# Modulation, turned weights and turned contexts inside the pairs of a four-layer transformer kernel

### What does this kernel compute?

```python
# each layer: modulation rows from the condition (silu in layers 0 to 2)
mod = silu(cond) @ w_ada + b_ada              # 9, 6, 6 and 6 rows of 256
h = layernorm(x) * (1 + scale) + shift        # before attention and MLP
x = x + gate * (attention(h) @ w_o + b_o)     # layer 3 has no gate
# layer 0, cross attention
scores = q @ k.T / 4
top_s, top_i = top_k(scores, 16)
o = softmax(top_s) @ v[top_i]
# layer 3: all weights are stored turned
qkv = h @ qkv_w.T
k, v = context @ k_w.T, context @ v_w.T       # the same context in every layer
# layer 1 normalises the context first; layers 0, 2 and 3 use it as it is
```

### Which lines change?

- Only layer 0's modulation (5 chunks, `EARLY`) is made before the pairs. The other 9 chunks and the 22 groups of turned weights become steps of the first pairs of layer 0 (mch, mo, mtn, me; grp, go), each with two small buffers, and take their turn in the four PSUM banks. Only chunks that hold gates are stored in DRAM.
- The adding of 1 to the scale rows moves into ScalarE's copy; the copy of turned weights moves from VectorE to ScalarE.
- The setup's common semaphore goes; the arena grows from 96 to 114 rows of 256. Loads are put in another order, x comes in eight parts, and the 13 bias loads go to ScalarE's queue.
- Layer 0 stores each turned context in DRAM, and layers 2 and 3 load it in place of turning it.
- The mask of the top 16 is made by a comparison on GpSimd in place of a second exponential on ScalarE.
- Orders of all engines are new, with six spans in place of four.

```diff
+SPANS = (1, PAIRS, 2 * PAIRS, 3 * PAIRS, N - 2)
...
+CHUNKS = [(0, c) for c in range(5)] + [(l, c) for l in (1, 2, 3) for c in range(3)]
+EARLY = 5
...
+    if kind in ("ctx", "ctx_turn", "ch"):
+
+        return l < 2
+    if kind == "cst":
+        return l == 0
+    if kind == "cld":
+        return l >= 2
...
-        arena = sb("arena", [P, 96 * C])
+        arena = sb("arena", [P, 114 * C])
...
+            def chunk_made(n):
+
+                wait(sp, *chunk_step("mo", n))
+                l, c = CHUNKS[n]
+                w = C if n == 4 else 512
+                if n in GATED:
+                    at = MOD0[l] * C + 512 * c
+                    sp.dma_start(mods_dram[:, at:at + w], mrow[:, n % 2, 0:w]).then_inc(s_modst[n % 2], 16)
+                if n + 2 < len(CHUNKS):
+                    load_mbias(n + 2)
+
+            sp.dma_start(cond[:, 0, :], dram["cond_1024"]).then_inc(s_cond, 16)
             sp.dma_start(const[:, :], dram["tables"]).then_inc(s_const, 16)
...
+            load_ada(0)
+            load_mbias(0)
+            load_x(0)
+            load_mbias(1)
+            load_ada(1)
+            load_part(0, "q")
+            load_part(0, "k")
+            load_part(0, "v")
+            load_x(1)
+            for n in range(2, EARLY):
+                load_ada(n)
+            for name in ("so", "xq", "xk", "xv", "xo"):
                 load_part(0, name)
...
+            for g in range(2):
+                sp.dma_start(cin[:, g, :, :], pair(dram["ctx_1024"][2 * g:2 * g + 2, :, :])).then_inc(s_ctx[g], 16)
+            for j in range(2, PAIRS):
+                load_x(j)
+            for n in range(2):
+                load_piece(n)
+            for n in range(EARLY):
+                chunk_made(n)
+            wait(sp, *chunk_step("mch", EARLY - 1))
             load_w1(0)
             load_w2(0)
             load_b2(0)
...
-            sp.wait_ge(s_mturned, len(MCHUNKS))
-            sp.sem_inc(s_setup, 1)
...
+                elif kind == "cst":
+                    wait(sp, "ch", g, X)
+                    sp.dma_start(cT_dram[j], cT[:, g % 2, :, :, :]).then_inc(s_cst[g % 2], 16)
+                elif kind == "cld":
+                    for made in ("k", "v"):
+                        wait(sp, made, g - 2, X)
+                    sp.wait_ge(s_cst[g % 2], 16 * (PAIRS // 2))
+                    sp.dma_start(cT[:, g % 2, :, :, :], cT_dram[j]).then_inc(s_cld[g % 2], 16)
...
                 elif kind == "mask":
-                    wait(pool, "le", g, a, i)
+
+                    wait(pool, "rest", g, a, i)
                     wait(pool, "xe", g, a, i)
                     r = i % R
                     p = prob[:, r, :, :].rearrange("p h t -> p (h t)")
                     rest = left[:, r % 2, :, :].rearrange("p h t -> p (h t)")
-                    nc.gpsimd.tensor_tensor(p, p, rest, ALU.subtract).then_inc(s["mask"], 1)
+                    nc.gpsimd.tensor_scalar(rest, rest, NEG, None, ALU.is_le).then_inc(s_taken, 1)
+                    pool.wait_ge(s_taken, NTH["mask", g, a, i])
+                    nc.gpsimd.tensor_tensor(p, p, rest, ALU.mult).then_inc(s["mask"], 1)
...
-                elif kind == "le":
-                    r = i % R
-                    wait(act, "rest", g, a, i)
-                    for h in range(HG):
-                        ins = nc.scalar.activation(left[:, r % 2, h, :], left[:, r % 2, h, :], ACT.Exp,
-                                                   bias=negm[:, r, h:h + 1], scale=SCALE)
-                    ins.then_inc(s["le"], 1)
...
-            for n in range(6):
-                group_out(n)
-            for n in range(len(MCHUNKS)):
-                chunk_out(n)
-            for n in range(6, len(GROUPS)):
-                group_out(n)
-            dve.wait_ge(s_mturned, len(MCHUNKS))
-            for row in SCALE_ROWS:
-                nc.vector.tensor_scalar(modT[:, row:row + 2, :], modT[:, row:row + 2, :], 1.0, None, ALU.add)\
-                    .then_inc(s_scale1, 1)
-            dve.wait_ge(s_x, 64)
-            dve.wait_ge(s_setup, 1)
             dve.wait_ge(s_zero, 5)
...
+                elif kind == "mo":
+                    n = chunk_no(j, i)
+                    w = C if n == 4 else 512
+                    wait(dve, "mch", g, M, i)
+                    dve.wait_ge(s_mbias[n % 2], 16 * (n // 2 + 1))
+                    if n >= 2:
+
+                        wait(dve, *chunk_step("mtn", n - 2))
+                        if mod_stored(n - 2):
+                            dve.wait_ge(s_modst[n % 2], 16 * mod_stored(n - 2))
+                    nc.vector.tensor_tensor(mrow[:, n % 2, 0:w], work_bank(("mch", g, M, i))[0:B, 0:w], mbias[:, n % 2, 0:w],
+                                            ALU.add).then_inc(s["mo"], 1)
...
                     if a == X and kind != "q":
-                        wait(pe, "ch", g, X)
-                        src = cT
+                        if l < 2:
+                            wait(pe, "ch", g, X)
+                        else:
+                            pe.wait_ge(s_cld[g % 2], 16 * ((g - 2 * PAIRS) // 2 + 1))
+                        src = cT[:, g % 2, :, :, :]
```

More of the change, by code:

```diff
@@ L109 @@
[L109 to L112, removed]
+        """mo.M5+1 c.S2+1 c.S3+1 c.X0+0 rest.X0+0 c.X1+0 rest.X1+0 c.X2+0 rest.X2+0 c.X3+0 mo.M6+1 rest.X3+0
@@ L149, with chunk_no, chunk_step, group_no @@
 FIRST, LAST = -4, N + 4
+CHUNKS = [(0, c) for c in range(5)] + [(l, c) for l in (1, 2, 3) for c in range(3)]
+EARLY = 5
+MOD_CHUNK0 = (0, 5, 8, 11)
+LN_CHUNK0 = 11
+GATED = {MOD_CHUNK0[l] + m // 2 for l in range(LAYERS) for m in LAYER[l]["gate"] if m is not None}
+N_LN, N_ATTN, N_W1, N_W2 = 6, 8, 4, 4
+N_GROUPS = N_LN + N_ATTN + N_W1 + N_W2
+GROUP_PAIR = 3
+N_LOADS = 17
+def chunk_no(j, i):
+    n = i if i < EARLY else EARLY + 2 * j + i - EARLY
+    return n if (j == 0 if i < EARLY else n < len(CHUNKS)) else None
+def chunk_step(kind, n):
+    return (kind, 0, M, n) if n < EARLY else (kind, (n - EARLY) // 2, M, EARLY + (n - EARLY) % 2)
+def group_no(j, i):
+    n = 5 * (j - GROUP_PAIR) + i
+    return n if j >= GROUP_PAIR and n < N_GROUPS else None
+def group_step(kind, n):
+    return (kind, GROUP_PAIR + n // 5, M, n % 5)
+def loads_of_group(n):
+    if n < N_LN + N_ATTN + N_W1:
+        return [6 + n // 2]
+    return [15, 16]
+def load_last(n):
+    return chunk_step("mch", EARLY + n) if n < 6 else group_step("grp", min(2 * (n - 6) + 1, N_GROUPS - 1))
 def applies(kind, l, a, i, j):
@@ L155, in applies @@
     topk = cfg["topk"] and a == X
-    if kind in ("rest", "xe", "le", "mask"):
+    if kind in ("rest", "xe", "mask"):
         return topk
@@ L167, in applies @@
         return cfg["bias"] or a == M
+    if kind in ("mch", "mo", "mtn", "me", "st", "ldm"):
+        n = chunk_no(j, i) if l == 0 else None
+        if kind == "ldm":
+            return n is not None and EARLY <= n < EARLY + 6
+        return n is not None and (kind != "st" or n >= EARLY)
+    if kind in ("grp", "go", "tst", "ldg"):
+        n = group_no(j, i) if l == 0 else None
+        if kind == "ldg":
+            return n is not None and n % 2 == 1 and 8 + n // 2 < N_LOADS
+        return n is not None and (kind != "tst" or n >= N_LN)
+    if kind in ("ctx", "ctx_turn", "ch"):
[4 more added lines that the diff above has]
+        return l >= 2
     if kind == "gate":
@@ L247, in build @@
         cond = sb("cond", [B, 2, C])
+        one = sb("one", [P, 1])
         condT = sb("condT", [P, 2, KC, B])
@@ L284, in build @@
         outT = part(2 * C, "p (r t) -> p r t", r=R)
+        act_a = part(2 * C, "p (b n) -> p b n", b=2)
+        hid = part(8 * C, "p (f n) -> p f n", f=FC)
+        turned = part(4 * C, "p (b n) -> p b n", b=2)
+        lnT = part(4 * C, "p (c n) -> p c n", c=KC)
+        mrow = part(4 * C, "p (b n) -> p b n", b=2)[0:B, :, :]
+        mbias = part(4 * C, "p (b n) -> p b n", b=2)[0:B, :, :]
+        at_raw = taken[0]
+        pieces = part(8 * C, "p (b n) -> p b n", b=2)
+        taken[0] = at_raw
         kT = part(2 * C, "p (c s t) -> p c s t", c=KC, s=2)
@@ L311, in build @@
         s_brow = sem("s_brow")
-        s_ada = [sem(f"s_ada{l}") for l in range(3)]
-        s_rawln = sem("s_rawln")
-        s_rawattn = sem("s_rawattn")
-        s_raww1 = sem("s_raww1")
-        s_raww2 = sem("s_raww2")
-        s_mbias = sem("s_mbias")
-        s_modst = [sem(f"s_modst{i}") for i in range(2)]
-        s_w3st = [sem(f"s_w3st{i}") for i in range(len(turned))]
-        s_x = sem("s_x")
+        s_ada = [sem(f"s_ada{n}") for n in range(EARLY)]
+        s_x = [sem(f"s_x{j}") for j in range(PAIRS)]
         s_half = sem("s_half")
@@ L330, in build @@
         s_bTs = sem("s_bTs")
-        s_grp = sem("s_grp")
-        s_grpout = sem("s_grpout")
-        s_mchunk = sem("s_mchunk")
-        s_mchout = sem("s_mchout")
-        s_mturn = sem("s_mturn")
-        s_mturned = sem("s_mturned")
-        s_setup = sem("s_setup")
```

(178 more changed lines are left out.)

334 lines of the change are left out of this document (141 added, 193 removed), and 4 rows, old and new, of the table ORDER.

### What did one profiled run look like?

One profiled execution on the slowest core, in us unless ns is written; L12 is line 12 of the kernel. 1 busy time (PEld: TensorE's weight loads), 2 busy tenths in 40 slices (PEclk: granted clock), 3 DMA queues, 4 the chain that ended last, 5 costly groups with the idle time before them and its releaser, 6 DMA issues.

```text
span 1864.2 us, 39543 instructions
## 1 busy us (share of the span) xinstructions
PE 1712.9 (92%) x14027; PEld 1398.5 (75%) x14027; DVE 1405.2 (75%) x4050; ACT 1100.2 (59%) x2465; POOL 388.6 (21%) x450
## 2 busy tenths in 40 slices
PE   3766799899989899999999999999999999999997
PEld 1245577777777778888888888888888888888876
DVE  1247999999999987777777766676677888888862
ACT  0025788779778766555566555555655555555553
POOL 0012232323232231122222111111111211111110
PEclk8868999999999999999999999999999999999999
DMA  9510000000001101000011011000001010000000
GB/s 314 167 70 24 24 13 18 18 18 13 18 7 56 33 21 63 18 18 14 17 38 35 26 49 41 18 15 10 30 18 35 27 40 13 12 12 13 2 12 12
DMA packets 53464, 65.54 MB, mean 35 GB/s; under 512 B 3324, under 2 KB 49384, under 8 KB 52744
## 3 DMA queue, kind: packets, MB, share of 16 engines
q1 hardware_dynamic: 53272, 63.02, 10.7%
HBM read 56.27 MB, written 6.73 MB: 34 GB/s over the span
## 4 chain that ended last, share of the span: by engine, by line
PE 78%; DVE 8%; issue 5%; ACT 4%; SPq 2%; POOL 2%; DMA 1%; ACTq 0%; DVEq 0%; POOLq 0%
PE bank L1163 14%; PE bank L1123 11%; PE bank L1174 10%; PE bank L1092 10%; PE bank L1112 7%; PE bank L1133 7%; PE bank L1089 5%; PE bank L1153 5%; PE bank L1140 3%; PE bank L1064 2%; POOL arena L609 1%; PE bank L1145 1%; DVE arena L861 1%; DVE arena L848 1%; DVE mx L928 1%
## 5 line engine op out<-in xcount | busy, mean ns | idle before, releaser
L928 DVE TENSOR_REDUCE mx<-bank 128x4 f32<-128x512 f32 x448 | 305.3, 682 | 78.2 <-PE bank L1112 76.4
L736 ACT ACTIVATE arena<-bank 128x512 f32<-128x512 f32 x448 | 249.7, 599 | 179.3 <-PE bank L1123 176.8
L932 DVE TENSOR_TENSOR arena<-bank,mx 128x512 f32<-128x512 f32 x448 | 309.8, 691 | 15.5
L1123 PE MATMUL bank<-const,arena 128*128 128x128 f32 x2048 | 286.3, 279 | 30.2 <-POOL arena L609 12.1
L1163 PE MATMUL bank<-arena,wm 128*128 128x256 f32 x1280 | 304.1, 382 | 1.7 <-ACT arena L665 1.7
L1123 PEld LDWEIGHTS bank<-const,arena 128*128 128x128 f32 x2048 | 234.6, 142 | 77.6 <-issue 42.1
L1163 PEld LDWEIGHTS bank<-arena,wm 128*128 128x128 f32 x1280 | 233.7, 190 | 36.5 <-issue 8.1
L1092 PE MATMUL bank<-arena,wa 128*128 128x256 f32 x1024 | 246.6, 385 | 1.8 <-ACT arena L665 1.8
L1174 PE MATMUL bank<-wm,arena 128*128 128x256 f32 x1024 | 234.4, 382 | 2.2 <-DVE arena L966 1.1
L1174 PEld LDWEIGHTS bank<-wm,arena 128*128 128x128 f32 x1024 | 190.1, 190 | 36.5 <-issue 7.6
L1092 PEld LDWEIGHTS bank<-arena,wa 128*128 128x128 f32 x1024 | 188.8, 193 | 27.9 <-issue 4.6
(11 more groups left out here) (90 smaller groups left out, 2431.5 us busy)
## 6 DMA issues: line engine op xcount, KB each, us to landing
arena<-mods_dram SPq DMA_DIRECT2D x56, 256.0 KB, 3.4
arena<-in_ctx_dram SPq DMA_DIRECT2D x32, 256.0 KB, 2.7
arena<-in_L_xcond_w_ada_dram SPq DMA_DIRECT2D x1, 2304.0 KB, 10.1
xr<-in_x_dram SPq DMA_DIRECT2D x4, 512.0 KB, 7.6
wm<-in_L_xcond_w_m_dram SPq DMA_DIRECT2D x1, 2048.0 KB, 8.0
wa_dram<-arena SPq DMA_DIRECT2D x8, 256.0 KB, 8.6
w_dram<-arena SPq DMA_DIRECT2D x8, 256.0 KB, 2.1
wm<-in_L_xcond_W_mlp_dram SPq DMA_DIRECT2D x2, 1024.0 KB, 5.2
```

The source lines that it names most:

```text
L736: nc.scalar.activation(p, src[:, :], ACT.Exp, scale=SCALE).then_inc(s["e"], 1)
L928: link(nc.vector.tensor_reduce(mx[:, r, :], sc, AX.X, ALU.max))
L932: nc.vector.tensor_tensor(prob[:, r, :, :], sc, mx[:, r, :].unsqueeze(2).to_broadcast([P, HG, T]), ALU.subtract).then_inc(s["c"], 1)
L1123: ins = turn(dst[:, h * T:(h + 1) * T], prob[:, r, h, :], ident)
```

### How long did it take before?

| what | value |
|---|---|
| time, median of 3 (lowest, highest) | 1867.78 us (1864.97, 1869.17) |
| profiled execution: its time, its span | 1865.95 us, 1864.2 us |
| TensorE (PE) busy | 1712.9 us, 92% |
| VectorE (DVE) busy | 1405.2 us, 75% |
| ScalarE (ACT) busy | 1100.2 us, 59% |
| GpSimd (POOL) busy | 388.6 us, 21% |
| chain that ended last | PE 78%, DVE 8%, issue 5%, ACT 4% |

### What did the forecast say?

The prediction took setup to precede all attention, VectorE to bound layer 0 until 687 us, and TensorE the rest. Start -65, layer 0 +12, contexts -17, clock and orders -17 from 1867.8 gave 1781; predicted 1780 us, range 1748 to 1812.

### What happened to the run time?

New time over old: 0.964, so faster.

The kernel after took 1798.64 us (median, 1797.09 to 1800.55), beside 1866.38 us for the kernel before: a ratio of 0.964, 95% interval [0.9626, 0.9654], 68 us less. The prediction of 1780 us lay 19 us under it.

What follows compares the result with a forecast made beforehand.

Steps and rivals of the forecast that it cites:

- The start: Before the first pair: first turn at about 40 us in place of 105.86, after a wait for biases; minus 65 us.
- Layer 0: VectorE-bound layer taking the rest of the setup and nine more bias additions: TensorE work fits its idle time; plus 12 us.
- warmer work and fuller ramp and tail: Setup work at clock 0.77 moves to a warm stretch, new orders may fill ramp and tail; minus 17 us for both.
- The 49 us: TensorE work moved into layer 0: nine chunks 21 us, turned weights 24 us, small turns some 4 us.
- the 96%: TensorE's expected busy share in layer 0 with the moved work, beside VectorE at 93%.
- The contexts: Layers 2 and 3, TensorE-bound: 64 turns at 0.273 us no longer made; minus 17 us.
- The comparison: Top-16 mask: ScalarE loses 256 exponentials of 0.398 us, not the limit; GpSimd gains work within capacity; no term in the sum.
- strongest way to the other side: Layer 0: GpSimd lengthens the top-16 chain by 83 us, VectorE waits for buffers; about 1875 us; slower given 0.03.
- The step that failed: New orders of all engines: expected only to perhaps fill ramp and tail, within minus 17 us shared with warmer setup work.
- the new orders may fill some of the ramp and tail: Kernel's ramp and tail: a possible gain, priced with the warmer setup work at minus 17 us together.
- The sum: Whole kernel: 1867.8 - 65 + 12 - 17 - 17 = 1781 us.

### Why was the prediction right in direction and 19 us too low?

**The start.** I expected the first pair to begin at about 40 us in place of 105.86, since the third row of biases would be requested only behind some thirty transfers. It began at 37.41 us, and VectorE did wait 10.22 us for those biases. That is 68.4 us for an expected 65, and it is the main cause of the measured 68 us: with the first pair held back to 106.25 us by 54 chained fills on GpSimd, and all else as in the kernel after, the time was 1867.88 us, 1.0015 [1.0, 1.0031] times the kernel before. All the rest that the change brought, good and bad, cancels out to nothing that can be measured in the median. (The profiled execution of that run, the fastest of ten, had a span of 1859.7 us, 4.5 us under the kernel before's.)

**Layer 0.** I charged 12 us for the moved chunks and turned weights and gave back 17 us for warmer work and fuller ramp and tail; the prediction didn't divide the 17, and I set all of it against layer 0 here. Layer 0, with all ahead of it, ended 75.1 us earlier, so everything beside the start came to minus 6.7 us; I had minus 5. That the two are so near is partly luck, as the parts are others than I had. The stretch from the first turn to the first search for the largest scores gave 10.3 us, and the rest of layer 0 took 3.6 us more, where I had charged 12. Here is that first stretch in the kernel before, in the kernel after, and in the kernel after with its start held back (columns: stretch, length, busy time of PE, PEld, DVE, ACT and POOL, granted clock, DMA share, GB/s):

```profile
105.90:162.00 56.10, 43.35 (x269) 32.58 (x269) 24.89 (x54) 22.79 (x48) 5.16 (x8) 0.72 0.08 23
```

```profile
37.40:83.20 45.80, 39.45 (x284) 27.09 (x285) 29.38 (x62) 21.67 (x51) 11.10 (x14) 0.96 0.51 163
```

```profile
106.00:153.40 47.40, 40.90 (x284) 28.11 (x285) 29.48 (x62) 21.80 (x51) 11.06 (x14) 0.92 0.22 65
```

The granted clock was 0.72 before and 0.96 after. With the start held back, TensorE had been idle for 69.82 us just before, and the stretch still took 47.4 us, at 0.92; so most of the 10.3 us doesn't hang on an early start. Whether it is the new orders or the clock that goes with them isn't separated by any run. TensorE fitted the moved work in where VectorE set the pace, 492.95 us of 546.4 in place of 477.03 of 547. The 49 us that I added up for the moved work, as duration times count, was too much: in the trace it makes 34.5 us of busy time (17.0 for the chunks, 13.5 for the turned weights, 4.0 for the small turns), and TensorE was busy for 90% of the stretch and not for the 96% that I had.

**The contexts.** I took minus 17 us for turning them once. With the contexts turned in every layer again the kernel took 1816.18 us, 17.5 us more. The size was right by luck: I had reckoned it as busy time of TensorE alone, and in the profiled executions, whose spans differ by 20.5 us, TensorE's busy time changed by 11 us only and its idle time by 9. One matrix product of a turn lasts 273 ns in the trace, but they overlap: 92 of them before made 13.8 us of busy time, 0.15 us each. Duration times count isn't what an engine gives back.

**The comparison.** I counted it as free, off the path. Put alone into the kernel before, it cost 0.44% [0.26%, 0.63%], of which 4.7 us showed in layer 0. What grew there is waiting: TensorE waited for GpSimd's mask for 17.6 us in place of 12.1, and VectorE for TensorE's row sums for 13.5 us in place of 8.8. So the strongest way to the other side that I named (a longer top-16 chain that costs 83 us) had the right sign and mechanism and was far too large.

GpSimd's work also made single operations of VectorE longer. The residual's addition, of two SBUF inputs, took 424 ns at least and up to 1500 ns; in some 515 us of layer 0 each addition that began during the mask's last step on GpSimd, itself of two inputs, ended 278 to 284 ns behind that step's end: 9 additions in the kernel before and 15 with the comparison added. Page "SBUF — State Buffer" of the Trainium skill, section "SBUF: two separate sides", says that VectorE and GpSimd share a pair of SBUF ports under an exclusive lock, which an operation of VectorE with two SBUF inputs wants too against one of GpSimd that reads SBUF. The traces agree for the mask's last step; for the comparison they don't in full, as 12 additions took about 425 ns wholly within the record of a comparison. This is not what the comparison cost, though: the additions grew by 5.3 us in layer 0, another small operation of VectorE shrank by 5.3 us, and VectorE's busy time in the whole kernel was 1404.5 us for 1405.2.

**The step that failed.** The prediction said that "the new orders may fill some of the ramp and tail", and gave them no price in the layers that TensorE bounds. They cost there. A pair of layer 1 took 50.4 us for 48.6, with the same work to do, and layer 1 as a whole 401.3 us for 388.9. With the old orders in layer 1 alone the kernel took 1788.46 us, 10.2 us less, at 48.6 us a pair. Together, layers 1 to 3 were to give 17 us back and took 6.2 us more (12.4 + 1.1 - 7.3): that is 23 us. The sum had minus 87 us and the spans differ by 68.9, a miss of 18: the 23, less the 5 us by which the start and layer 0 did better. In layer 2 the same new orders hide the gain of the contexts: it took 396.0 us with them turned once and 404.0 with them turned again, beside 394.9 before. So about 9 us more are the orders' there, and in layer 3 some 3 us (342.7 with the contexts turned again, 339.9 before), argued from that run and not tried by itself.

**What the orders do wrong.** TensorE's idle time in layer 1 went from 0 to 8.5 us in 398, in waits for VectorE's addition of the residual and for ScalarE's exponential, each of which frees one of four PSUM banks. Its busy time rose by 3.5 us for the same work. The loss isn't the same in every execution: with the start held back, and the same orders, layer 1 took 398.2 us. The other visible change, 32 table loads of ScalarE in that layer in place of 16 at 1.283 us each, isn't the cause: with the loads back to 16 the kernel took 1800.03 us and TensorE's idle time stayed at 9.3 us. Page "ScalarE: Activation LUTs" of the Trainium skill, section "What ACT_TABLE_LOAD costs", gives the same 1283 ns for a load; the trace agrees. What separates the old order from the new step by step, and which of the steps that differ frees a bank too late, stays open, as the orders of TensorE, ScalarE, VectorE and GpSimd were put back together.

**The sum.** Start -68.4, the rest of layer 0 -6.7, layer 1 +12.4, layer 2 +1.1, layer 3 -7.3: -68.9 us, the difference of the two spans.

### What carries over to other kernels?

Work that stands ahead of the first tile on every engine counted one to one here, and moved into a stage that another engine bounds, most of it was hidden: find that stage first, by each engine's busy time in each stage. Price the moved work by the busy time of such operations in a trace, not by the duration of one times their count. When a change brings new orders for the whole program, price them by the steady time of one tile in each stage, before and after; a stage in which nothing else was changed shows their cost alone. And before an operation is moved to an engine with room, ask who waits for its result: the freed engine wasn't the bound, and the longer way over the loaded one kept TensorE waiting.

### What did the runs show of the hardware that I had not expected?

- ScalarE's table loads were free in a stage that TensorE bounds: 16 loads of 1.283 us less in layer 1 and as many in layer 2, 41 us of ScalarE in all (1088.2 to 1046.9), moved the time by nothing that could be measured (1800.03 us beside 1798.64).
- An addition of two SBUF operands on VectorE, 128x256, lasted 424 to 1500 ns. It goes by what GpSimd does at that moment, not by its load: the mean was 576 ns with 165 us of GpSimd in 515 us of layer 0, 694 ns with 258 us in 520, but 554 ns in the kernel after with 255 us in 515. Each one that began during a two-input operation of GpSimd ended 278 to 284 ns behind it.
- The normalisation's write on VectorE, one SBUF operand of 128x256 in and out, took about 405 ns mostly, but up to 1436 ns in the kernel after, where its mean in 515 us of layer 0 was 626 ns for 405 in the kernel before. That made 11 us more of VectorE there, in the stage that it bounds.
- A start 68.8 us later cost 69.2 us in the median, but a start 5.7 us earlier shortened the span by 2.7 us and the median by 1.4, less than it varies from run to run.
